# A fused embedding, local attention and mixture-of-experts block: the attention stage reordered, with values for four heads at a time and the top two taken from the logits

### Which function is being tuned?

```python
h = emb_table[x] + positional_encoding                    # (2, 2048, 256)
# local attention: 16 heads of 16, blocks of 128 queries over 3 x 128 keys
scores = einsum('bhnqd,bhnkd->bhnqk', qb, kwin) * scale
scores = where(|kpos - qpos| <= 128 and inside, scores, -1e30)
out = einsum('bhnqk,bhnkd->bhnqd', softmax(scores), vwin)
h = h + out @ Wout + bout                                 # qkv came from layernorm(h)
# experts: the best 2 of 8
x = layernorm(h)
gate_scores = softmax(x @ Wg + bg)
topk_scores, topk_idx = top_k(gate_scores, 2)
topk_scores = topk_scores / (sum(topk_scores) + 1e-08)
h = h + sum over e of (gelu(x @ W1[e] + b1[e]) @ W2[e] + b2[e]) * combine_w[e]
```

### What was edited?

The order of the tile loop is unrolled into `TILES + 5` steps and set anew on each engine. Values are summed for four heads in one go (`QUADS`, with `s_pv` counted in quads). The transpose of the maxima moves from bank 0 to bank 7. The low half of the attention output is subtracted on GpSimd instead of VectorE. The two best experts and their indices come from the logits, the two exponentials are taken by ScalarE in a second small activation, and softmax and its second `max` go away. The projection of a tile moves into the same step as its transposes.

```diff
-ROUTE_STEPS = 16
+ROUTE_STEPS = 13
+DRAIN = 5
...
 # GpSimd
+            def att_lo(t):
+                wait(pool, s_ahi, t + 1)
+                g_.tensor_tensor(a16[:, 1, :], att, a16[:, 0, :], ALU.subtract).then_inc(s_alo, 1)
...
+                for p in range(PAIRS):
+                    if p == 4 and known(t, -1):
+                        att_lo(t - 1)
+                    if known(t):
+                        select(t, p)
+                    if p == 0 and known(t, -3):
+                        x_lo(*tile(t, -3)[1:])
+                    if p == 3 and known(t, -2):
                         inv_std(t - 2)
+                    if p in (1, 2) and known(t, -5):
+                        scatter(*tile(t, -5), (p - 1,))
...
 # ScalarE
                 a_.activation(g8[:, 1, :], psum[:, 7, 0:E], ACT.Exp, bias=gs[:, 0:1], scale=1.0 / PS,
                               accum_out=gs[:, 1:2]).then_inc(s_ge, 1)
+                a_.activation(g8[:, 2, 0:TOPK], g8[:, 0, 0:TOPK], ACT.Exp, bias=gs[:, 0:1], scale=1.0 / PS,
+                              accum_out=gs[:, 2:3]).then_inc(s_ge, 1)
+
+            def exponent(t, p):
+                wait(act, s_pt, t * PAIRS + p + 1)
+                wait(act, s_pv, t * QUADS + p // 2 - 1)
...
+                    if p == 2 and known(t, -1):
+                        out_copy(t - 1)
+                    if p == 4 and known(t, -3):
+                        x_copy(t - 3)
                     if p == 6 and known(t, -1):
+                        att_copy(t - 1)
+                    if known(t):
+                        exponent(t, p)
+                    if p == 3 and known(t, -1):
                         att_hi(t - 1)
+                    if p == 5 and known(t, -3):
                         gate_exp(t - 3)
+                    if p == 7 and known(t, -2):
+                        x_hi(*tile(t, -2))
...
 # VectorE
-                v_.tensor_scalar(mT[:], psum[0:H, 0, 0:P], -1.0, -60000.0, ALU.mult, ALU.max).then_inc(s_mT, 1)
+                v_.tensor_scalar(mT[:], psum[0:H, 7, P:2 * P], -1.0, -60000.0, ALU.mult, ALU.max).then_inc(s_mT, 1)
...
-            def att_lo(t):
-                wait(dve, s_ahi, t + 1)
-                v_.tensor_tensor(a16[:, 1, :], att, a16[:, 0, :], ALU.subtract).then_inc(s_alo, 1)
...
                 v_.max(g8[:, 0, :], psum[:, 7, 0:E]).then_inc(s_rt, 1)
-                wait(dve, s_rt, t * ROUTE_STEPS + 1)
-                wait(dve, s_ge, t)
+                held(dve, k.s_passed, (s_rt, t * ROUTE_STEPS + 1))
+                v_.max_index(gi[:], g8[:, 0, :], psum[:, 7, 0:E]).then_inc(s_rt, 1)
...
+                def one_hot(c):
+                    v_.tensor_tensor(g8[:, 5 + c, :], k.iota_e[:], g8[:, 4, c:c + 1].to_broadcast([P, E]),
+                                     ALU.is_equal).then_inc(s_rt, 1)
...
-                    v_.tensor_scalar(g8[:, 2, :], g8[:, 1, :], gs[:, 2:3], None, ALU.mult).then_inc(s_rt, 1)
-                    v_.max(g8[:, 3, :], g8[:, 2, :]).then_inc(s_rt, 1)
-                    v_.tensor_scalar(g8[:, 5, :], k.iota_e[:], g8[:, 4, 0:1], None, ALU.is_equal).then_inc(s_rt, 1)
...
+                for p in range(PAIRS):
                     if known(t, 2):
+                        maxima(*tile(t, 2), 2 * p)
+                        maxima(*tile(t, 2), 2 * p + 1)
+                    if known(t, -1):
+                        if p == 2:
+                            normalise(t - 1)
+                        if p == 7:
+                            residual(*tile(t, -1))
+                    if known(t, -2):
+                        if p == 0:
+                            statistics(*tile(t, -2)[1:], 0)
+                        if p == 1:
+                            statistics(*tile(t, -2)[1:], 1)
+                            statistics(*tile(t, -2)[1:], 2)
+                        if p == 6:
+                            norm2(*tile(t, -2)[1:])
+                    if p == 1 and known(t, 1):
+                        wait(dve, s_mrow[t % RING], (t // RING + 1) * 16)
+                        negate_max(t + 1)
+                    if known(t, -4):
+                        if p == 0:
+                            route(*tile(t, -4), 7)
+                        for n in ((), (0, 1), (), (2, 3), (4,), (), (), ())[p]:
+                            place(*tile(t, -4), n)
                     if known(t, -3):
+                        if p == 4:
                             gate_max(t - 3)
+                        for n in ((), (), (), (), (), (0, 1, 2), (3,), (4, 5, 6))[p]:
+                            route(*tile(t, -3), n)
...
 # TensorE
             def max_transpose(u, t):
                 wait(pe, s_max, t * H + H)
-                nc.tensor.transpose(psum[0:H, 0, 0:P], mx[:, u % 2, :], ident32[:]).then_inc(s_mtr, 1)
+                wait(pe, s_mT, t)
+                wait(pe, s_h2, t - 2)
+                nc.tensor.transpose(psum[0:H, 7, P:2 * P], mx[:, u % 2, :], ident32[:]).then_inc(s_mtr, 1)
...
-                wait(pe, s_sel, (t * PAIRS + p + 1) * 2)
+                wait(pe, s_sel, (t * PAIRS + 2 * q + 2) * 2)
                 for j in range(3):
-                    for a in range(2):
-                        s = 2 * p + a
-                        last = nc.tensor.matmul(psum[32 * (s % 4):32 * (s % 4) + VW, 6, (s // 4) * P:(s // 4 + 1) * P],
+                    for n in range(4):
+                        p, a = 2 * q + n // 2, n % 2
+                        last = nc.tensor.matmul(psum[32 * n:32 * n + VW, 6, q * P:(q + 1) * P],
                                                 vs[:, u % 2, j, a * PAIRS + p, :], probs[:, p % 4, j, a, :],
                                                 start=(j == 0), stop=(j == 2), skip_group_check=True)
...
             def att_transpose(t):
                 wait(pe, s_alo, t + 1)
+                wait(pe, s_ge, (t - 1) * 2)
...
+                    if known(t, 2):
+                        scores(*tile(t, 2), 2 * p)
+                    if known(t):
+                        scores_t(*tile(t), p)
+                    if known(t, 2):
+                        scores(*tile(t, 2), 2 * p + 1)
+                    if p == 1:
+                        if known(t, -1):
+                            values(*tile(t, -1), QUADS - 1)
+                        if known(t, -4):
+                            rank(t - 4)
                         if known(t, 1):
+                            max_transpose((t + 1) % RING, t + 1)
+                    if p == 2 and known(t, -1):
+                        out_transpose(t - 1)
+                    if p in (3, 5, 7) and known(t):
+                        values(*tile(t), p // 2 - 1)
                     if p == 3 and known(t, -3):
+                        x_transpose(*tile(t, -3)[1:])
+                    if p == 4 and known(t, -3):
                         gate(t - 3)
                     if p == 5 and known(t, -1):
                         att_transpose(t - 1)
+                    if p == 6 and known(t, -1):
+                        project(t - 1)
```

More of the change, by code:

```diff
@@ L62 @@
 ONES_ROW = 112
+QUADS = H // 4
 LISTED = E * REGION + SLOT
@@ L669, in over_tiles, with known, tile @@
         def over_tiles(step):
[L671 to L676, removed]
+            for t in range(TILES + DRAIN):
+                step(t)
+        def known(t, n=0):
+            return 0 <= t + n < TILES
+        def tile(t, n=0):
+            return (t + n) // RING, (t + n) % RING, t + n
         def flat_pt(p):
@@ L686, in load @@
                 t = i * RING + u
-                wait(sp, s_pv, (t - RING) * PAIRS + PAIRS)
+                wait(sp, s_pv, (t - RING) * QUADS + QUADS)
                 at = t * P + (t // NB) * 2 * P
@@ L711, in load_values @@
                 at = t * P + (t // NB) * 2 * P
-                wait(sp, s_pv, (t - 1) * PAIRS)
+                wait(sp, s_pv, (t - 1) * QUADS)
                 sp.dma_start(vs[:, r, :, :, :].rearrange("p j h w -> p j (h w)"),
@@ L736, in store_x, with body @@
                 sp.dma_start(k.x_rows[bass.ds(t * P, P), :], x2[:, u, :]).then_inc(s_xo[u], 16)
-            def body(i, u, t):
+            def body(t):
                 if known(t, 1):
-                    max_row(*ahead(i, u, 1))
+                    max_row(*tile(t, 1)[:2])
                 if known(t, 3):
-                    load(*ahead(i, u, 3))
-                    load_mask(*ahead(i, u, 3))
+                    load(*tile(t, 3)[:2])
+                    load_mask(*tile(t, 3)[:2])
                 if known(t, 1):
-                    load_values(*ahead(i, u, 1))
+                    load_values(*tile(t, 1)[:2])
+                if known(t, -3):
+                    store_x(*tile(t, -3)[:2])
                 if known(t, -2):
[L747 to L750, removed]
+                    store(*tile(t, -2)[:2])
+                if known(t):
+                    load_residual(*tile(t)[:2])
             for t in range(3):
@@ L756, in _ @@
                 load_mask(0, t) if t < 2 else None
```

(178 more changed lines are left out.)

58 lines of the change are left out of this document (7 added, 51 removed).

### What does the profiler show before the change?

The page is one execution under the profiler, slowest core; times in us unless marked ns, Lnnn a source line. Parts: engine busy times, 40 slices in busy tenths (PEclk is TensorE's granted clock), DMA queues, the critical chain, the costliest instruction groups (busy, mean ns, idle before and its releaser), DMA issues. The chain is left out here.

```text
span 1217.3 us, 31984 instructions
## 1 busy us (share of the span) xinstructions
PE 1048.1 (86%) x9912; PEld 744.2 (61%) x9913; DVE 776.0 (64%) x2701; ACT 541.8 (45%) x967; POOL 646.0 (53%) x928
## 2 busy tenths in 40 slices
PE   0796974999999999999999971599999999999995
PEld 0242430555555555655555650489999899998995
DVE  6676766667888888888888743345554455544452
ACT  2464550455555555555555551333343334433341
POOL 6424241345555665555555662256666666666653
PEclk9978685899999999999999995799999999999998
DMA  6678784344444444445544310233322232222322
GB/s 222 203 239 287 254 287 103 90 94 110 106 105 107 107 114 110 96 113 109 111 104 103 84 45 22 68 38 53 48 46 49 48 52 44 46 48 51 51 45 27
DMA packets 151373, 122.95 MB, mean 101 GB/s; under 512 B 52490, under 2 KB 144906, under 8 KB 151117
## 3 DMA queue, kind: packets, MB, share of 16 engines
q1 hardware_dynamic: 132060, 95.23, 30.0%
q0 software_dynamic: 19200, 26.33, 11.8%
HBM read 84.05 MB, written 37.59 MB: 100 GB/s over the span
## 5 line engine op out<-in xcount | busy, mean ns | idle before, releaser
L902 DVE CUSTOM_DVE_ANT_0 junk<-psum,masks 128x384 bf16<-128x384 f32 x512 | 276.8, 550 | 67.5 <-PE psum L1112 62.0
L863 ACT ACTIVATE probs<-psum 128x768 f32<-128x768 f32 x256 | 207.4, 811 | 210.0 <-PE psum L1126 207.9
L1390 ACT ACTIVATE gel<-psum,b_col 128x256 f32<-128x256 f32 x312 | 131.0, 471 | 254.7 <-PE psum L1527 254.7
L1366 POOL DMA_INDIRECT out<-y,dst_row x78 | 158.0, 2025 | 158.4 <-DVE y L1477 139.6
L798 POOL TENSOR_SCALAR_AFFINE_SELECT probs<-probs 128x256 f32<-128x256 f32 x256 | 107.8, 421 | 230.5 <-ACT probs L863 229.2
L1138 PE MATMUL psum<-probs,vs 128*17 128x128 f32 x3072 | 214.7, 275 | 1.9 <-POOL probs L800 1.4
L1527 PE MATMUL psum<-xT_e,w 128*128 128x256 f16 x1872 | 212.5, 274 | 2.8 <-ACT xT_e L1381 2.8
L1542 PE MATMUL psum<-w,h 128*128 x1872 | 210.6, 273 | 0.0
L1527 PEld LDWEIGHTS psum<-xT_e,w 128*128 x1872 | 183.9, 98 | 25.3 <-issue 3.2
L1112 PE MATMUL psum<-ks,qz 112*128 112x384 f16 x512 | 149.3, 341 | 54.6 <-DMA ks<-valid_row 18.8
L1542 PEld LDWEIGHTS psum<-w,h 128*128 128x128 f16 x1872 | 181.6, 98 | 20.4
(11 more groups left out here) (152 smaller groups left out, 1210.1 us busy)
## 6 DMA issues: line engine op xcount, KB each, us to landing
w_in<-w SPq DMA_DIRECT2D x32, 512.0 KB, 5.4
vs<-v_rows SPq DMA_DIRECT2D x32, 408.0 KB, 4.7
ks<-k_stack SPq DMA_DIRECT2D x64, 192.0 KB
ks<-k_stack SPq DMA_DIRECT2D x64, 96.0 KB
v_rows<-v_t SPq DMA_DIRECT2D x8, 544.0 KB, 4.1
pe_xs<-pe_tab SPq DMA_DIRECT2D x32, 128.0 KB, 4.4
h_rows<-h_t SPq DMA_DIRECT2D x32, 128.0 KB, 4.0
q_stack<-qk SPq DMA_DIRECT2D x32, 128.0 KB, 2.2
```

The source lines that it names most:

```text
L863: a_.activation(probs[:, p % 4, :, :, :].rearrange("p j a t -> p (j a t)"), flat_pt(p), ACT.Exp, scale=SCALE).then_inc(s_exp, 1)
L902: v_.tensor_tensor_reduce(out=junk[:, s % 2, :], in0=psum[:, s % 2, 0:3 * P], in1=masks[:, r, :], scale=1.0, scalar=-3.0e38, op0=ALU.add, ...
L1366: nc.gpsimd.indirect_dma_start(k.out, bass.IndirectOffsetOnAxis(dst_row[:, u, h:h + 1], 0), y[:, u, h, :], None, compute_op=ALU.add).then_ ...
L1390: nc.scalar.activation(gel[:, u % 2, f, :], psum[:, bank, at:at + SLOT], ACT.Gelu_apprx_tanh, bias=k.b1_col[:, bass.ds(e * FC + f, 1)], sc ...
```

### How long did it take before?

| | before |
|---|---|
| time, median of 3 runs | 1218.95 us (1217.32 to 1220.0) |
| profiled execution's own time | 1219.09 us |
| its span | 1217.3 us |
| PE (TensorE) busy | 1048.1 us, 86% |
| DVE (VectorE) busy | 776.0 us, 64% |
| ACT (ScalarE) busy | 541.8 us, 45% |
| POOL (GpSimd) busy | 646.0 us, 53% |
| one tile of attention: the x2 transpose starts at 411.19 us and, 17 tiles on, at 685.70 us | 16.15 us |

### Faster or slower?

The edit saved 4.3% of the run time.

| | before | after |
|---|---|---|
| time, median | 1219.09 us (4 runs) | 1165.34 us (1163.75 to 1169.27, 4 runs) |
| ratio to before | | 0.9566, 95% interval 0.954 to 0.9592 |
| profiled execution's own time, and its span | 1219.09 us, 1217.3 us | 1169.27 us, 1167.4 us |
| one tile of attention, mean of 26 | 16.14 us | 14.82 us |
| first x2 transpose of the stage starts at | 265.98 us | 256.82 us |

The kernel is 53.8 us faster. The two traces differ by 49.9 us, and all of it lies in the attention stage: 9.2 us ahead of its first x2 transpose, 34.4 us in 26 steady tiles ((16.14 - 14.82) x 26), 6.5 us in its last tiles. The last x2 transpose starts at 743.3 us before and at 693.2 us after, so the stage before runs on to about 743 us and not to 715. The experts take what they took.

A forecast was written before the change was run, and what follows sets the result against it. TensorE was taken to set attention's pace; 16.15 - 2.5 - 0.6 + 0.9 + 0.3 = 14.25 us a tile, 1.9 us less over 32 tiles, 61 us, giving 1158 us, range 1122 to 1196.

The forecast's parts named there:

- values summed for four heads in one block: Attention values: four blocks of 24 instructions, about 3.9 us a tile, replace eight totalling about 6.4 us; 2.5 us less.
- VectorE stays under TensorE's pace: Attention tile: VectorE loses the low half, most of a comparison and small routing steps, about 1.7 of 13.2 us.
- A new wait ahead of the transposes of the attention output: Attention tile: the output's transpose stands behind the sixth exponential and two small ones, costing about 0.9 us.
- Taking the maxima's transpose out of bank 0: Attention tile: removes about 0.6 us in which the scores waited for bank 0's reader.
- the chain through bank 7 in one step: Attention tile: worded as taking off another 0.3 us, but entered in the sum as plus 0.3 us.
- Prologue and tail stay: Outside the attention tiles: prologue, tail and experts keep their time; only 32 tiles get shorter, 1.9 us each.
- The way to a slower kernel: Attention: four column groups overlap no more than two, three 0.9 us bank 7 stalls; 1235 us, slower at 0.07.

### Why was the prediction right in the time, the direction and the cause, and which of its steps failed?

The forecast was 1158 us, 1122 to 1196; the kernel takes 1165.3 us, 53.8 us less than before.

**The main cause: values summed for four heads in one block.** It was forecast as the largest term, 2.5 us a tile. It is the main cause, but it works only with the rest: put into the kernel before by itself it gave 21.6 us (1197.6 us), the rest of the change without it gave 10.0 us (1209.2 us), together they gave 53.8 us. Its largest term was mis-sized. The forecast had four blocks of 24 instructions at 30 ns each with 0.25 us of change, 3.9 us a tile against 6.4 us; a block takes 0.85 us, so four take 3.4 us where eight of 0.84 us took 6.7 us, 3.3 us less. The reason given, that four column groups overlap further than two, holds: the 12 matmuls of a block of two heads start within 0.56 us, in pairs 0.11 us apart, and the 24 of a block of four heads within 0.58 us, in fours 0.11 us apart. By these starts, as an estimate, 0.55 of the 0.83 us saved a pair of old blocks are the wider overlap, and 0.27 us is that the last matmul's latency stands once and not twice. With the block split into two halves of two heads each it took 1.08 us, and the kernel 1181.1 us; the halves write different column groups and overlap in part, so this run doesn't isolate either share. In the timelines the weight loads wait about 0.2 us for no other engine ahead of a values block, and again ahead of what follows it. The Trainium skill, "TensorEngine Tiling (Array Packing)", section "Key Properties", says that changing the tiling mode drains the engine; these gaps agree with it, though no run here changed the mode alone.

**VectorE stays under TensorE's pace, 1.7 us a tile lighter.** This step failed in size, by nearly all of it. VectorE is busy 13.05 us a tile (211.27 of 240 us, times 14.82), where it was 13.2 us. The low half and the second maximum did go, and the comparison of 0.94 us became one of 0.21 us. But the forecast took whole durations off a busy time, and VectorE's instructions overlap: their durations add up to 17.7 us a tile before and 16.7 us after, so 1.1 us went, and of the 0.94 us comparison only 0.48 us had no other instruction beside it. And the small steps of the routing that stayed became longer. Groups by shape, mean ns as the number before the second bar, of before and then of after, from 170 us to 670 and 620 us:

```profile
L996 DVE TENSOR_SCALAR entry<-g,gs 128x2 f32<-128x2 f32 x25 | 6.5, 260 | 0.0
...
L1026 DVE CAST pos_t<-g 128x2 int32<-128x2 f32 x24 | 3.9, 164 | 0.0
...
L979 DVE SCALAR_TENSOR_TENSOR gs<-g 128x1 f32<-128x1 f32 x25 | 3.5, 141 | 0.0
```

```profile
L1005 DVE CAST pos_t<-g 128x2 int32<-128x2 f32 x24 | 11.8, 492 | 0.0
...
L975 DVE TENSOR_TENSOR entry<-g,gs 128x2 f32<-128x2 f32 x25 | 9.6, 382 | 0.9
...
L967 DVE SCALAR_TENSOR_TENSOR gs<-gs 128x1 f32<-128x1 f32 x25 | 8.9, 356 | 0.0
```

This didn't enter the forecast's sum, and in the kernel after VectorE waits more for masks than for anything else. With the stack and mask loads left out it is busy 58 of 60 us and is the limit. What the low half on GpSimd is worth by itself wasn't tried.

**A new wait ahead of the transposes of the attention output, 0.9 us a tile.** Right in kind, somewhat large: TensorE waits there 17.0 us over 26 tiles, 0.65 us each. Cutting the wait by the second exponential took 6.2 us off where no load was late (1133.3 to 1127.2 us).

**Taking the maxima's transpose out of bank 0, 0.6 us a tile less; the chain through bank 7 in one step, 0.3 us more.** Neither was isolated. With everything of the change but the four-head blocks a quiet tile took 15.39 us where it had been 16.16 us, but the mean of 26 tiles stayed at 16.17 us, for late loads. The transpose has a price that the forecast didn't see: it now comes behind the last values of the older tile, and the row of maxima holds the queue of the loads up, 30.9 us over the steady tiles where it was 1.1 us.

**What the forecast left out: the loads.** It took the pace from TensorE and never asked whether the transfers of the next tiles keep up with a shorter tile. They don't. From the row of maxima to the landing of the stacks is about 10 us, issued by one queue in order, and in a tile of 13.7 us they land at or after the moment at which they are needed. Part of this is the rest of the change and not the pace: at the same quiet tile of 15.39 us the stacks landed 3.4 us ahead of their first use with the blocks alone, in the old order, and 0.45 us ahead with the rest of the change alone. TensorE waited 29.0 us for them in 383 us of the stage, and its clock was at the 1.2 GHz level for 34 us of them, in seven stretches that each begin at such a wait: behind one of 1.78 us the granted clock was 0.56 over 6.5 us. With the loads left out after the fourth tile the kernel took 1133.3 us: the loads cost 32.0 us, more than half of what the change gained. How much of this is the waiting, the clock and the moved bytes wasn't separated. The mean tile came to 14.82 us, where 14.25 us was forecast, although a tile with its loads in time takes 13.7 us.

**Prologue and tail stay.** Wrong for the ends of the stage: 9.2 us came off ahead of the first x2 transpose and 6.5 us in the last tiles. The steady gain was 34.4 us over 26 tiles, where 1.9 us a tile had been forecast, 49 us; that the time came out 7 us from the forecast is in part luck, as these gains stand against the loads that it left out. The rest of the change alone shortened the two ends by 4.6 and 6.1 us, the four-head blocks alone by 1.9 and 0.9 us.

**The way to a slower kernel** was four column groups that overlap no more than two, with stalls of bank 7 three times a tile. Neither came: the four groups overlap in full, and TensorE has one wait of size a tile on the way through bank 7, the one above. The price put on it, 0.5 us a tile, doesn't follow from its terms either: three stalls of 0.9 us, less 0.6 us for bank 0 and some 0.5 us for the blocks, are about 1.6 us.

### What carries over to other kernels?

When the engine that sets the pace of a software pipeline gets lighter, or its steps change their order, work out the lead of every load again: time from the earliest moment of issue to landing, against the moment of first use. Look also at what stands ahead of a load in its queue; here one small transfer that came later held nine loads up. A load that had slack becomes a wait, and on TensorE such a wait can cost more than itself, since the granted clock fell behind several of them. Here shortening another wait, from 17.0 to 9.9 us in all, made the kernel 24 us slower, and the same edit gained 6 us once no load was late. Small matmuls on parts of the array are best issued in few long blocks that use all four column groups: two blocks of two heads took 1.68 us, one of two halves 1.08 us, one of four heads in turn 0.85 us.

### What did the runs show of the hardware that was not expected?

- 24 float32 matmul instructions of 17 columns over 128 columns of data took 1.68 us in two blocks with other matmuls between, 1.08 us in one block of two halves, 0.85 us with four column groups in turn. Starts come 0.11 us apart on each column group in all three, whether two or four groups are at work; the two halves, each on its own two groups, overlap in part.
- One wait of 1.78 us on TensorE was followed, 1.2 us later, by the lower clock: 6.5 us at a mean granted clock of 0.56, in which TensorE was busy throughout. In the 6 us around that wait it was busy for 3.46 us.
- VectorE's steps on 2 to 8 columns took 141 to 260 ns in one order and 356 to 492 ns in another. The long ones often lie beside an instruction of GpSimd: the cast of 0.65 us at 408.05 us beside a power of 0.59 us on GpSimd at 408.14 us. That GpSimd is the cause wasn't tested.
